# Second layer's experts: a tile's matrices copied to a fixed place as TensorE's weights, the first product written turned

## What was changed

The step works on three tiles instead of four. ScalarE copies both first matrices of the tile `after` (128x896) to `wl[k]`, and TensorE uses 112-column pieces of it as weights against the turned rows: eight products of 128 columns write a and g already turned, so that the hidden rows are no longer turned nor copied back. VectorE's product writes `hT` directly. The second product, and with it VectorE's copy of the result, now belongs to `before`, one tile after `now`, where it belonged to `last`. The result has a bank for each k. GpSimd's and SyncE's programs are unchanged.

```diff
 def steps(eng, step):
-                    step((r + 1, 0), (r + 1, 1), (r, 1), (r, 0))
-                    step((r + 1, 1), (r + 2, 0), (r + 1, 0), (r, 1))
+                    step((r + 1, 0), (r + 1, 1), (r, 1))
+                    step((r + 1, 1), (r + 2, 0), (r + 1, 0))
...
 TensorE
-                    for i in range(2):
-                        mm = pe.matmul(ps[2 * k + i][:, 0:I1], xT[:, k, :],
-                                       m.w13[:, bass.ds(e * 2 + i, 1), :].rearrange("p e i -> p (e i)"),
-                                       start=True, stop=True)
+                    pe.wait_ge(S["w"][k], r + 1)
+                    for half, done in enumerate(("a_ps", "g_ps")):
+                        for i in range(NIC):
+                            mm = pe.matmul(ps[2 * k + half][0:IC, i * P:(i + 1) * P],
+                                           wl[:, k, half * I1 + i * IC:half * I1 + (i + 1) * IC], xT[:, k, :],
+                                           start=True, stop=True)
+                        mm.then_inc(S[done][k], 1)
...
-                    for i in range(NIC):
-                        mm = pe.transpose(ps[6 + k][0:IC, i * P:(i + 1) * P], h[:, k, i * IC:(i + 1) * IC], ident)
-                if last is not None:
-                    r, k = last
-                    pe.wait_ge(S["hT"][k], r + 2)
-                    pe.wait_ge(S["y"][1 - k], r + k + 1)
+                    pe.wait_ge(S["y"][k], r + 1)
                     for i in range(NIC):
-                        mm = pe.matmul(ps[5][:, 0:D], hT[:, k, i, :],
+                        mm = pe.matmul(ps[5 + k][:, 0:D], hT[:, k, i, :],
...
 ScalarE
+                    act.activation(wl[:, k, :], m.w13[:, bass.ds(2 * e, 2), :].rearrange("p e i -> p (e i)"),
+                                   ACT.Copy).then_inc(S["w"][k], 1)
...
-                    act.activation(hT[:, k], ps[6 + k][0:IC, :].rearrange("p (i t) -> p i t", i=NIC),
-                                   ACT.Copy).then_inc(S["hT"][k], 1)
...
 VectorE
-                    dve.tensor_tensor(h[:, k, :], a[:, k, :], ps[2 * k + 1][:, 0:I1], ALU.mult).then_inc(S["h"][k], 1)
-                if last is not None:
-                    r, k = last
+                    dve.tensor_tensor(hT[:, k].rearrange("p i t -> p (i t)"), a[:, k, :], ps[2 * k + 1][0:IC, :],
+                                      ALU.mult).then_inc(S["h"][k], 1)
+                if before is not None:
+                    r, k = before
                     dve.wait_ge(S["y_ps"][k], r + 2)
                     dve.wait_ge(S["y_free"][k], r + 1)
                     dve.tensor_copy(dst[k][:], m.to_row[:, bass.ds(2 * r + k, 1)]).then_inc(S["dst"][k], 1)
                     dve.wait_ge(S["dst"][k], r + 1)
-                    dve.tensor_copy(y[k][:], ps[5][:, 0:D]).then_inc(S["y"][k], 1)
+                    dve.tensor_copy(y[k][:], ps[5 + k][:, 0:D]).then_inc(S["y"][k], 1)
```

More of the change, by code:

```diff
@@ L2202, in sb @@
             return ctx.enter_context(nc.sbuf_tensor("x_" + n, s, dt))
+        wl = sb("wl", [P, 2, 2 * I1])
         xT = sb("xT", [P, 2, P])
-        a = sb("a", [P, 2, I1])
-        h = sb("h", [P, 2, I1])
+        a = sb("a", [IC, 2, NIC * P])
         hT = sb("hT", [IC, 2, NIC, P])
@@ L2211, in moe_phase @@
         xg = (sb("xg0", [P, D]), sb("xg1", [P, D]))
-        names = "src rows xT_ps xT ag_ps a h hT_ps hT y_ps y y_free dst sent".split()
+        names = "src rows xT_ps xT w a_ps g_ps a h y_ps y y_free dst sent".split()
         S = {n: sem(n) for n in names}
-        FREE = "h hT y_ps hT_ps y y_free".split()
+        FREE = "h y_ps y y_free".split()
         ident = m.const[:, C_ID:C_ID + P]
@@ L2221, in steps, with expert @@
         def steps(eng, step):
-            step(None, (0, 0), None, None)
-            step((0, 0), (0, 1), None, None)
-            step((0, 1), (1, 0), (0, 0), None)
+            step(None, (0, 0), None)
+            step((0, 0), (0, 1), None)
+            step((0, 1), (1, 0), (0, 0))
             with eng.Fori(0, (R - 2) // 2, 1) as four:
                 for r in (2 * four, 2 * four + 1):
-                    step((r + 1, 0), (r + 1, 1), (r, 1), (r, 0))
-                    step((r + 1, 1), (r + 2, 0), (r + 1, 0), (r, 1))
[L2230 to L2233, removed]
+                    step((r + 1, 0), (r + 1, 1), (r, 1))
+                    step((r + 1, 1), (r + 2, 0), (r + 1, 0))
+            step((R - 1, 0), (R - 1, 1), (R - 2, 1))
+            step((R - 1, 1), None, (R - 1, 0))
+            step(None, None, (R - 1, 1))
+        def expert(eng, r, k):
+            return eng.value_load(m.etile[0:1, bass.ds(2 * r + k, 1)], min_val=0, max_val=E1 - 1)
         @block.gpsimd
@@ L2276, in _, with step @@
         def _(pe):
[L2277 to L2285, removed]
-                    for i in range(2):
-                        mm = pe.matmul(ps[2 * k + i][:, 0:I1], xT[:, k, :],
-                                       m.w13[:, bass.ds(e * 2 + i, 1), :].rearrange("p e i -> p (e i)"),
-                                       start=True, stop=True)
-                    mm.then_inc(S["ag_ps"][k], 1)
-                if last is not None:
-                    e = expert(*last)
+            def step(now, after, before):
+                if before is not None:
+                    e = expert(pe, *before)
                 if after is not None:
@@ L2295, in step @@
                     pe.wait_ge(S["rows"][k], 16 * (r + 1))
-                    pe.transpose(ps[4][:, 0:P], xg[k][:], ident).then_inc(S["xT_ps"][k], 1)
+                    pe.transpose(ps[4 + 3 * k][:, 0:P], xg[k][:], ident).then_inc(S["xT_ps"][k], 1)
+                if now is not None:
+                    r, k = now
+                    pe.wait_ge(S["xT"][k], r + 1)
+                    pe.wait_ge(S["w"][k], r + 1)
+                    pe.wait_ge(S["h"][k], r + 1)
+                    for half, done in enumerate(("a_ps", "g_ps")):
[4 more added lines that the diff above has]
+                        mm.then_inc(S[done][k], 1)
                 if before is not None:
@@ L2299, in step @@
                     pe.wait_ge(S["h"][k], r + 2)
-                    pe.wait_ge(S["hT"][k], r + 1)
+                    pe.wait_ge(S["y"][k], r + 1)
                     for i in range(NIC):
-                        mm = pe.transpose(ps[6 + k][0:IC, i * P:(i + 1) * P], h[:, k, i * IC:(i + 1) * IC], ident)
-                    mm.then_inc(S["hT_ps"][k], 1)
-                if last is not None:
-                    r, k = last
-                    pe.wait_ge(S["hT"][k], r + 2)
-                    pe.wait_ge(S["y"][1 - k], r + k + 1)
-                    for i in range(NIC):
-                        mm = pe.matmul(ps[5][:, 0:D], hT[:, k, i, :],
+                        mm = pe.matmul(ps[5 + k][:, 0:D], hT[:, k, i, :],
                                        m.w2d[:, bass.ds(e * NIC + i, 1), :].rearrange("p e d -> p (e d)"),
@@ L2319, in _, with step @@
             act.preload_act_table_set("silu_and_others")
-            def step(now, after, before, last):
+            def step(now, after, before):
+                if after is not None:
+                    r, k = after
+                    e = expert(act, r, k)
+                    act.wait_ge(S["xT_ps"][k], r + 1)
+                    act.activation(xT[:, k, :], ps[4 + 3 * k][:, 0:P], ACT.Copy).then_inc(S["xT"][k], 1)
+                    act.activation(wl[:, k, :], m.w13[:, bass.ds(2 * e, 2), :].rearrange("p e i -> p (e i)"),
+                                   ACT.Copy).then_inc(S["w"][k], 1)
                 if now is not None:
                     r, k = now
-                    act.wait_ge(S["ag_ps"][k], r + 1)
+                    act.wait_ge(S["a_ps"][k], r + 1)
                     act.wait_ge(S["h"][k], r + 1)
[L2326 to L2334, removed]
-                    act.activation(hT[:, k], ps[6 + k][0:IC, :].rearrange("p (i t) -> p i t", i=NIC),
-                                   ACT.Copy).then_inc(S["hT"][k], 1)
+                    act.activation(a[:, k, :], ps[2 * k][0:IC, :], ACT.Silu).then_inc(S["a"][k], 1)
             steps(act, step)
@@ L2349, in step @@
                     dve.wait_ge(S["a"][k], r + 1)
-                    dve.wait_ge(S["hT_ps"][k], r + 1)
-                    dve.tensor_tensor(h[:, k, :], a[:, k, :], ps[2 * k + 1][:, 0:I1], ALU.mult).then_inc(S["h"][k], 1)
-                if last is not None:
-                    r, k = last
+                    dve.wait_ge(S["g_ps"][k], r + 1)
+                    dve.wait_ge(S["y_ps"][k], r + 1)
+                    dve.tensor_tensor(hT[:, k].rearrange("p i t -> p (i t)"), a[:, k, :], ps[2 * k + 1][0:IC, :],
+                                      ALU.mult).then_inc(S["h"][k], 1)
+                if before is not None:
+                    r, k = before
                     dve.wait_ge(S["y_ps"][k], r + 2)
```

## What the kernel has to compute

```python
a = jnp.einsum('th,eih->eti', hf, w1)          # h = 128, i = 448
g = jnp.einsum('th,eih->eti', hf, w3)
eo = jnp.einsum('eti,ehi->eth', jax.nn.silu(a) * g, w2)
out = jnp.einsum('eth,te->th', eo, cw)         # two experts for each row
```

## Where the time went without the edit

| what | us |
|---|---|
| median of 3 runs | 1274.68 (1272.08 to 1278.48) |
| profiled execution, its time | 1271.08 |
| its span | 1269.2 |
| TensorE busy, whole span | 1040.8 (82%) |
| expert stage, 1040 to 1080: TensorE busy | 37.94 of 40, granted clock 1.00 |
| the same stretch: VectorE, ScalarE, GpSimd busy | 13.84, 14.62, 23.77 |
| gather lists ahead of the stage, 960 to 981: TensorE busy | 8.96 of 21, granted clock 0.50 |
| ScalarE's scaling of all first matrices, 128x7168 (L2078) | 6.27 |

### Its profile

One profiled execution on the slowest core, in us unless ns is written; L12 is line 12 of the kernel. 1 busy time (PEld: TensorE's weight loads), 2 busy tenths in 40 slices (PEclk: granted clock), 3 DMA queues, 4 the chain that ended last, 5 costly groups with the idle time before them and its releaser, 6 DMA issues. The chain is left out here.

```text
span 1269.2 us, 24931 instructions
## 1 busy us (share of the span) xinstructions
PE 1040.8 (82%) x7318; PEld 810.0 (64%) x7319; DVE 821.2 (65%) x1599; ACT 691.8 (55%) x1561; POOL 614.7 (48%) x922
## 2 busy tenths in 40 slices
PE   3999949999998888888888888871872899998980
PEld 2677623677877778888888887760542566666660
DVE  3687756222356999999999999980579233333335
ACT  2565414433138888888888888821562333333334
POOL 1000004000117999999999999950110466555550
PEclk9998879999999999999999999985795999999995
DMA  6000000866120000000000000006010211111116
GB/s 209 2 2 0 1 19 22 196 154 145 34 78 15 14 14 12 12 13 19 18 12 12 12 12 12 12 1 207 17 50 0 63 39 41 37 36 39 37 37 201
DMA packets 51615, 59.09 MB, mean 47 GB/s; under 512 B 5418, under 2 KB 45299, under 8 KB 50307
## 3 DMA queue, kind: packets, MB, share of 16 engines
q1 hardware_dynamic: 45794, 43.28, 12.9%
q0 software_dynamic: 4608, 9.45, 2.6%
q10 hardware_dynamic: 1168, 5.82, 1.3%
HBM read 49.32 MB, written 9.21 MB: 46 GB/s over the span
## 5 line engine op out<-in xcount | busy, mean ns | idle before, releaser
L1255 DVE TENSOR_TENSOR_SCAN s_hs<-s_dA,bank 128x1024 f32<-128x1024 f32 x128 | 291.6, 2278 | 9.2 <-PE bank L1653 8.2
L1514 POOL TENSOR_SCALAR s_dbuT<-s_dtuT,s_BT 128x256 f32<-128x256 f32 x512 | 241.0, 492 | 11.4 <-POOL s_bc L1450 5.4
L1373 ACT ACTIVATE s_dA<-s_dt,aneg 128x255 f32<-128x255 f32 x512 | 211.8, 495 | 0.2
L1653 PE MATMUL bank<-const,s_dbuT 128*128 128x128 f32 x1024 | 134.9, 275 | 1.6 <-POOL s_dbuT L1514 1.6
L2287 PE MATMUL bank<-w,x_xT 128*128 x288 | 125.7, 559 | 12.1 <-issue 7.1
L1266 DVE TENSOR_TENSOR s_hc<-s_hs,bank 128x1024 f32<-128x1024 f32 (+1 forms) x128 | 130.3, 1018 | 5.8 <-PE bank L1680 1.5
L1671 PE MATMUL bank<-const,s_hc 128*128 128x128 f32 x832 | 114.3, 277 | 21.0 <-DVE s_hc L1266 21.0
L2245 POOL DMA_INDIRECT x_xg<-hf_rows,x_src x72 | 69.7, 968 | 123.9 <-issue 69.0
L1653 PEld LDWEIGHTS bank<-const,s_dbuT 128*128 128x128 f32 x1024 | 115.8, 142 | 5.1 <-POOL s_dbuT L1514 2.6
L2326 ACT ACTIVATE x_a<-bank 128x448 f32<-128x448 f32 x72 | 39.1, 543 | 145.5 <-PE bank L2287 140.3
L1671 PEld LDWEIGHTS bank<-const,s_hc 128*128 128x128 f32 x832 | 95.7, 142 | 24.8 <-DVE s_hc L1266 24.8
(11 more groups left out here) (304 smaller groups left out, 2131.4 us busy)
## 6 DMA issues: line engine op xcount, KB each, us to landing
xn<-prob_d SPq DMA_DIRECT2D x16, 512.0 KB, 8.8
s_Crow<-C_rows SPq DMA_DIRECT2D x48, 128.0 KB, 2.8
w<-in_w SPq DMA_DIRECT2D x16, 256.0 KB, 3.1
o_yr<-y_rows SPq DMA_DIRECT2D x8, 512.0 KB, 7.3
w<-in_w ACTq DMA_DIRECT2D x1, 3584.0 KB, 13.0
x_res<-in_x SPq DMA_DIRECT2D x4, 512.0 KB, 9.6
gate<-gates_d SPq DMA_DIRECT2D x2, 1024.0 KB, 5.9
spread<-place_d SPq DMA_DIRECT2D x8, 256.0 KB
```

The lines of the kernel that those rows point to most:

```text
L1255: dve.tensor_tensor_scan(flat(hs[:, j % 2]), flat(dA[:, j % RING]), bDbu[j % 2], 0.0, ALU.mult, ALU.add).then_inc(S["scanned"], 1)
L1373: ins = act.activation(dA[:, j % RING, h, n, 1:], dt[:, k, h, 1:], ACT.Exp, scale=m.aneg[:, h, 2 * j + n:2 * j + n + 1])
L1514: ins = pool.tensor_scalar(dbuT[:, j % RING, c, n, :], dtuT[:, k, c, :], BT[:, k, c, 2 * j + n:2 * j + n + 1], 1.0, ALU.mult, ALU.mult)
L1653: mm = pe.transpose(out[:, h, n, c * P:(c + 1) * P], dbuT[:, j % RING, c, n, h * P:(h + 1) * P], ident)
```

## A guess before measuring

The prediction took a loop through the send's landing, not TensorE, as the bound: 5.2 us instead of 2.94 on 66 tiles, plus 149 us, about 3 given back, at worst 25 more for the clock; 1423 us, range 1402 to 1450.

## On the chip

The kernel now needs 9.2% more time.

The changed kernel takes 1391.52 us (median of 10 runs, 1388.07 to 1400.51) against 1274.62 us for the kernel before beside it (10 runs, 1267.1 to 1282.84). The ratio is 1.092, with a 95% interval of 1.088 to 1.095: slower by 117 us. Its profiled execution took 1390.37 us and its span is 1388.5 us, 119.3 us longer than the 1269.2 us of before.

What follows compares the result with a forecast made beforehand.

Steps and rivals of the forecast that it cites:

- The round: Source list to fetch, send, landing and VectorE's two copies, all within one step: 5.2 us for each of 66 tiles.
- The tile before: Time per tile of the kernel before, put at 2.94 us; replacing it by 5.2 us on 66 tiles adds 149 us.
- About 3 us given back by the other tiles and the shorter drain: Tiles not fetched in GpSimd's loop, and the shorter pipeline's drain, return about 3 us of the 149 us added.
- A gain of 0.16 us a tile for TensorE alone: TensorE's tile becomes 25 passes, about 2.78 us, so TensorE alone would gain 0.16 us a tile.
- the way to the other side: Landing doesn't hold VectorE's next list; TensorE's 0.16 us on 72 tiles gives 1263 us; faster by over 0.5%: chance 0.06.
- The clock: TensorE, about half busy, may fall to 1.2 GHz; its 25 passes then take 5.6 us, at worst 25 us more.
- ScalarE's copy: ScalarE's new copy of the first matrices, about 0.9 us, was said to fit.

## Review

### Why the direction was right and the size was not

**The main cause.** The changed kernel is 117 us slower because its shallower pipeline closes a loop through the landing of a send. VectorE's copy of a tile's result moved one step nearer to its hidden rows. It needs the landing of a send that GpSimd issues only after a fetch, and that fetch needs the source list that VectorE writes at the start of the same step. A step can't be shorter than the whole round: 5.11 us by the trace, 5.23 on average, against 3.40 before. Three runs show it from both sides. With the sends put ahead of the fetches, and all of the new arithmetic kept, the changed kernel took 1286.16 us. With only VectorE's copy moved back one step it took 1277.56 us, level with the 1276.74 of the kernel before beside it. With the sends one tile later, the kernel before, with none of the new arithmetic, took 1399.43 us.

**The round, forecast as 5.2 us a tile: right.** It was added up from the kernel before, in which it still had two steps of room: 0.94 from source list to fetch, 1.27 from fetch to send, 2.49 from send until VectorE goes on, 0.48 for VectorE's two copies. After the change the pieces are 0.93, 1.27, 2.50 and 0.41. About half of it is one send: 2.50 us from its start until VectorE goes on. The Trainium skill (DMA: Bandwidth & Descriptors, "Anatomy of one DMA — SWDGE (gpsimd) path") puts a GpSimd DMA at 2.0 us plus its bytes by 436 GB/s, and says that most of the fixed part is the wait for the written data to be confirmed. An estimate by these figures for the 64 KB of a send is 2.15 us. The trace agrees within 0.15: it has 2.3 us (median) from a send to its landing; the 2.50 include SyncE's step behind it. What the 2.3 us are made of no run here shows.

**The tile before, taken as 2.94 us: wrong, and this is the step that failed.** The prediction multiplied 66 tiles by 5.2 - 2.94 and came to 149 us more, 1423 us in all, with 1402 as the lowest time (its stated terms add up to 1421; nothing in it accounts for the other 2). The 2.94 us are one tile in a quiet part of the trace: TensorE's turns at 1204.53 and 1207.47 are 2.94 apart, the sends at 1204.25 and 1207.17 2.92. Over 65 tiles the kernel before took 3.40 us each (fetches from 1002.08 to 1222.92), with single tiles of 2.56 to 5.98 us. With that mean the same sum is 66 x (5.23 - 3.40) = 121 us, where 117 were measured. The stage's length would have told it, had its end been read right: tiles that follow each other only until about 1205 us make (1205 - 990) / 72 = 3.0 us a tile, but the last turn starts at 1227.54 and the last second product at 1234.76. TensorE's busy time, 37.94 of the 40 us from 1040 to 1080, seemed to bear out the 2.94, but only 12 fetches start in those 40 us, one every 3.3: the busy time of pipelined matmuls, whose ends are modelled, was no measure of the pace here.

**About 3 us given back by the other tiles and the shorter drain: about half of it.** From the stage's first fetch to the first of GpSimd's loop it took 16.64 us before and 15.86 after, and from the loop's last fetch to the end of the span 46.28 and 45.53: 1.5 us together.

**A gain of 0.16 us a tile for TensorE alone: not seen.** The 16 narrow passes and the turn ahead of them do run at about 0.11 us each: with the eight of the second product they take 2.81 us from turn to turn (1098.63 to 1101.44 in the changed kernel with the sends ahead of the fetches). But with the loop opened the changed kernel took 3.61 us a tile with the sends ahead of the fetches and 3.48 us with VectorE's copy one step later, not less than the 3.40 of before. So the way to the other side, 1263 us if the landing didn't hold VectorE, did not come about in either kernel with the loop opened (1286.16 and 1277.56 us). What kept both at 3.5 to 3.6 us is open. The late signals in the next section but one are a candidate; that they are the reason isn't shown.

**The clock: no cost seen.** TensorE's granted clock fell to 1.2 GHz for parts of the stage (0.83 on average from 1120 to 1160 us). The forecast allowed up to 25 us for it. GpSimd's fetches kept their pace, 16 GpSimd instructions in 40 us at a mean of 0.96 and at 0.83 alike.

**ScalarE's copy: it fits.** It took 0.94 us a tile, for which 0.9 was put down, and the two kernels that kept it and only opened the loop stayed within 1% of the kernel before.

### What to carry to other kernels

When a pipeline loses a stage, follow each "buffer free" signal round the engines, through the issue order of the queue that sends and through in-order engines, and count in how many steps the loop closes. Its length divided by those steps is a floor for the step, whatever the busiest engine has to do. And take the cost of a step of the old kernel from its mean over the whole stage, not from a quiet pair of neighbours: a difference is only as good as the number that is subtracted.

### What had not been expected of the hardware

By the trace, signals of TensorE come up to 3 us after the modelled end of their operations, several in one burst. Timeline of the changed kernel with the sends ahead of the fetches, 1097 to 1103 us:

```profile
1097.80 0.94 PE L2299 MATMUL bank<-w2d,x_hT 112*128 x7
...
1098.63 0.33 PE L2282 MATMUL bank<-const,x_xg 128*128 128x128 f32 x1
...
1098.80 1.91 PE L2290 MATMUL bank<-x_xT,x_wl 128*112 128x128 f32 x16
...
1100.54 1.06 PE L2299 MATMUL bank<-w2d,x_hT 112*128 x8
...
1101.44 0.27 PE L2282 MATMUL bank<-const,x_xg 128*128 128x128 f32 x1
1101.82 0.28 ACT L2316 ACTIVATE x_xT<-bank 128x128 f32<-128x128 f32 x1 [4.06 <-DMA xn<-prob_d]
1101.90 0.15 DVE L2345 COPY x_dst<-to_row 128x1 uint32 x1 [3.27 <-remote]
...
1103.04 1.97 PE L2290 MATMUL bank<-x_xT,x_wl 128*112 128x128 f32 x16 [1.33 <-ACT x_xT L2316]
```

ScalarE waits for the rows turned at 1098.63 and copies them only at 1101.82; VectorE waits for the second product that starts at 1097.80 and goes on at 1101.90. The trace's semaphore events say why (modelled ends of TensorE's operations and the signals that belong to them, on the same clock as the timeline):

```
end 1098.75 second product, k=1       signal 1101.77
end 1098.96 turned rows, k=0          signal 1101.80
end 1099.84 a, k=1                    signal 1101.89
end 1100.71 g, k=1                    signal 1101.98
end 1101.60 second product, k=0       signal 1102.08
end 1101.71 turned rows, k=1          signal 1102.11
```

Eight passes of 0.11 us lie between the ends of a and g, but only 0.09 us between their signals, so the spacing of the signals isn't that of the work. They came when TensorE had run out of work and waited (idle from 1101.71 to 1103.04). The releasers that the view names there ("DMA xn", "remote") are inferred, and are not the cause. Counted over 215 us of each stage (from about 989 us on), as signals 0.1 to 4 us after the modelled end: 77 of 250 in the kernel before (0.85 us late on average), 165 of 232 in the changed kernel with the sends ahead of the fetches (1.56), 118 of 250 in the one with VectorE's copy one step later (1.67), but 1 of 174 in the changed kernel itself and 0 of 167 in the kernel before with its sends one tile later, where TensorE stops in every tile. The page PSUM — Partial Sum Buffer of the Trainium skill ("Engine vs sequencer instructions") says that a signal attached to an engine's instruction fires when that instruction is complete. The first ones here were 3 us after the modelled end, so either these ends are early or the signal is held; no run tells the two apart, nor whether the late signals set the 3.4 to 3.6 us of a tile.

A wait of TensorE for its own signal was dear: one a tile made the kernel before 46 us slower (1271.87 to 1318.31), where 14 were expected of it.
